# Layer 1 of a two-layer graph attention kernel: probabilities transposed by DMA, AV in fp16 parts two steps later, x rows kept in a ring

### What does this kernel compute?

```python
h = jnp.maximum(_layernorm(x, axis=-1), 0.0)
x = x + _L1_gnn_ref(h, adj, L1_gnn_Wq, L1_gnn_Wk, L1_gnn_Wv, L1_gnn_Wo, L1_gnn_bo)

def _L1_gnn_ref(x, adjacency_mask, Wq, Wk, Wv, Wo, bo):   # 4 heads of 64
    q = split_heads(x @ Wq)
    k = split_heads(x @ Wk)
    v = split_heads(x @ Wv)
    sim = jnp.einsum('bhid,bhjd->bhij', q, k) * scale
    sim = jnp.where(adjacency_mask[:, None, :, :], sim, neg)
    attn = jax.nn.softmax(sim, axis=-1)
    out = jnp.einsum('bhij,bhjd->bhid', attn, v)
    out = out.transpose(0, 2, 1, 3).reshape(x.shape[0], x.shape[1], INNER)
    return out @ Wo + bo
```

### What does the change do?

The probabilities are multiplied by 2^14 and split into fp16 parts (high on ScalarE, low on VectorE), and one DMA transposes both parts into a ring of four. TensorE's fp32 transposes and ScalarE's copy of them are gone. V is kept in fp16 parts as well, and AV is three fp16 products per head; AV of graph n-2 and the output projection of graph n-4 are done in step n, and the results of AV have two buffers. The x rows stay in a ring of 20 graphs from the layer norm to the residual, so the second load of each is gone. The low part of h moves from VectorE to GpSimd, and the factors of the layer norm are made for four graphs at a time instead of two. The order of work on every engine is set anew.

```diff
...
-        v_sb = sb("v_sb", [P, 2, QUAD, INNER])
+        v_hi = sb("v_hi", [P, 2, QUAD, INNER], F16)
+        v_lo = sb("v_lo", [P, 2, QUAD, INNER], F16)
         hT = sb("hT", [P, 2, 2 * KT, QUAD * P], F16)
         h16 = sb("h16", [P, 2, 2 * D], F16)
         xg = prepared["xg"]
+        ring = prepared["room"][:, 0:RING * D].rearrange("p (r n) -> p r n", r=RING)
         h32 = sb("h32", [P, 2, D])
...
-        npT = sb("npT", [P, HB, P])
-        aT_hi = sb("aT_hi", [P, PAIRS1, P], F16)
-        aT_lo = sb("aT_lo", [P, PAIRS1, P], F16)
+        p16 = sb("p16", [P, 2, 2, HB, P], F16)
+        pT = sb("pT", [P, 4, 2 * HB, P], F16)
+        aT_hi = sb("aT_hi", [P, 2, PAIRS1, P], F16)
+        aT_lo = sb("aT_lo", [P, 2, PAIRS1, P], F16)
         xres = sb("xres", [P, 2, D])
...
+
+            return (first_loaded[i], 16) if i < QUAD else (x_loaded[i % (2 * QUAD)], 16 * ((i - QUAD) // (2 * QUAD) + 1))
 
         block = ctx.enter_context(nc.Block())
 
         @block.sync
         def _(sp):
-            for n in range(2):
-                sp.dma_start(mask_u8[:, n], adjt[n]).then_inc(mask_loaded[n], 16)
...
-
             def load_x(i):
-                sp.wait_ge(relu_done, count(i - QUAD + 1))
-                sp.dma_start(xg[:, i % QUAD], x1[i]).then_inc(x_loaded[i % QUAD], 16)
-
-            def load_residual(i):
-                sp.wait_ge(out_done, count(i - 1))
-                sp.dma_start(xres[:, i % 2], x1[i]).then_inc(xres_loaded[i % 2], 16)
+                if i >= 2 * QUAD:
+                    sp.wait_ge(relu_done, count(i - 2 * QUAD + 1))
+                if i >= RING + QUAD:
+                    sp.wait_ge(res_ready, count(i - RING + 1))
+                sp.dma_start(row(i), x1[i]).then_inc(row_loaded(i)[0], 16)
 
             def store(i):
                 sp.wait_ge(out_done, count(i + 1))
...
 
-            for i in range(2 * QUAD):
+            def transpose_p(n):
+                sp.wait_ge(plo_done, count(n + 1))
+                if n >= 4:
+                    sp.wait_ge(av_ready, count(n - 3))
+                sp.dma_start_transpose(pT[:, n % 4], p16[:, n % 2].rearrange("p s h n -> p (s h n)")).then_inc(
+                    pT_loaded[n % 2], 16)
...
+            for n in range(2):
+                sp.dma_start(mask_u8[:, n], adjt[n]).then_inc(mask_loaded[n], 16)
+            sp.dma_start(bo_rows[:], bo.partition_broadcast(P)).then_inc(bo_loaded, 16)
+            for i in range(2 * QUAD + 1):
                 transpose_h(i)
-            load_residual(0)
-            transpose_h(2 * QUAD)
-            load_x(3 * QUAD)
+                if i + 2 * QUAD == RING - QUAD:
+                    sp.wait_ge(prep_lo, 4)
+                load_x(i + 2 * QUAD)
             for n in range(B):
                 t = n // QUAD
-                if n + 9 < B:
+                first = n + 9 < B and (n + 9) % QUAD
+                if first:
                     transpose_h(n + 9)
-                if n + 13 < B:
-                    load_x(n + 13)
+                transpose_p(n)
+                if n + 9 < B and not first:
+                    transpose_h(n + 9)
+                if n + 17 < B:
+                    load_x(n + 17)
                 if n % QUAD == 0 and t + 2 < GROUPS:
                     sp.wait_ge(mask_ready, count(t + 1))
                     sp.dma_start(mask_u8[:, t % 2], adjt[t + 2]).then_inc(mask_loaded[t % 2], 16)
-                if n + 1 < B:
-                    load_residual(n + 1)
-                if n:
-                    store(n - 1)
-            store(B - 1)
+                if n >= 5:
+                    store(n - 5)
+            for i in range(B - 5, B):
...
-            def factors(i, width):
-                layer_norm_factors(nc, pool, bn_done, ln_chain, i, width, ln_st, consts)
-
+            def factors(i):
+                layer_norm_factors(nc, pool, bn_done, ln_chain, i, QUAD, ln_st, consts)
+
+            def h_low(i):
+                pool.wait_ge(hhi_done, count(i + 1))
+                nc.gpsimd.tensor_tensor(h16[:, i % 2, D:], h32[:, i % 2], h16[:, i % 2, 0:D],
+                                        ALU.subtract).then_inc(hlo_done, 1)
+
+            def add_bias(i):
+                loaded, value = row_loaded(i)
+                pool.wait_ge(loaded, value)
+                pool.wait_ge(out_done, count(i - 1))
+                nc.gpsimd.tensor_tensor(xres[:, i % 2], row(i), bo_rows[:], ALU.add).then_inc(res_ready, 1)
+
+            factors(QUAD)
             convert_mask(0)
-            factors(QUAD, QUAD)
-            factors(2 * QUAD, 2)
+            pool.wait_ge(hlo_done, count(QUAD))
+            for j in range(QUAD):
+                h_low(QUAD + j)
+            factors(2 * QUAD)
+            h_low(2 * QUAD)
             pool.wait_ge(bo_loaded, 16)
             for n in range(B):
-                if n % 2 == 0 and n + 10 < B:
-                    factors(n + 10, 2)
-                if n % QUAD == 1 and n // QUAD + 1 < GROUPS:
+                if n + 9 < B:
+                    h_low(n + 9)
+                if n >= 3:
+                    add_bias(n - 3)
+                if n % QUAD == 1 and n + 11 < B:
+                    factors(n + 11)
+                if n % QUAD == 2 and n // QUAD + 1 < GROUPS:
                     convert_mask(n // QUAD + 1)
-                pool.wait_ge(xres_loaded[n % 2], 16 * (n // 2 + 1))
-                nc.gpsimd.tensor_tensor(xres[:, n % 2], xres[:, n % 2], bo_rows[:], ALU.add).then_inc(res_ready, 1)
+            for i in range(B - 3, B):
+                add_bias(i)
 
         @block.scalar
         def _(act):
@@ -1093,10 +1131,10 @@
                 act.sem_inc(s, BASE)
 
...
                     nc.scalar.activation(k_sb[:, g % 2, c // 2], ps_pj[0][:], ACT.Copy, scale=unscale["k"]).then_inc(k_done, 1)
+
+            def v_high(i):
+                act.wait_ge(vp_ready, count(i + 1))
+                if i >= 2 * QUAD:
+                    act.wait_ge(av_ready, count(i - 2 * QUAD + 1))
+                nc.scalar.copy(v_hi[:, i // QUAD % 2, i % QUAD], ps_pj[1][:, 0:INNER]).then_inc(vhi_done, 1)
 
...
-            def npT_copy(n):
-                act.wait_ge(pt_ready, count(n + 1))
-                act.wait_ge(av_ready, count(n))
-                nc.scalar.copy(npT[:], ps_pt[:].rearrange("p (h n) -> p h n", h=HB)).then_inc(npT_done, 1)
+            def p_high(n):
+                act.wait_ge(np_done, count(n + 1))
+                act.wait_ge(pT_loaded[n % 2], 16 * (n // 2))
+                nc.scalar.activation(p16[:, n % 2, 0], nprobs[:], ACT.Copy, scale=F16_SCALE).then_inc(phi_done, 1)
 
             def aT_high(n):
                 act.wait_ge(av_ready, count(n + 1))
-                act.wait_ge(o_ready, count(n))
-                nc.scalar.copy(aT_hi[:], ps_av[:, 0:PAIRS1 * P].rearrange("p (k n) -> p k n", k=PAIRS1)).then_inc(ahi_done, 1)
+                act.wait_ge(o_ready, count(n - 1))
+                nc.scalar.activation(aT_hi[:, n % 2], ps_av[:, 0:PAIRS1 * P].rearrange("p (k n) -> p k n", k=PAIRS1), ACT.Copy,
+                                     scale=1.0 / F16_SCALE).then_inc(ahi_done, 1)
 
...
             for n in range(B):
                 if n + QUAD < B:
                     qk_copy(n + QUAD)
-                npT_copy(n)
-                if n + 1 < B:
-                    exps(n + 1)
-                aT_high(n)
                 if n + 10 < B:
                     relu(n + 10)
                     h_high(n + 10)
+                if n + 1 < B:
+                    exps(n + 1)
+                if n + QUAD < B:
+                    v_high(n + QUAD)
+                if n >= 2:
+                    aT_high(n - 2)
+                if n + 1 < B:
+                    p_high(n + 1)
+            aT_high(B - 2)
+            aT_high(B - 1)
...
-            def v_copy(i):
-                dve.wait_ge(vp_ready, count(i + 1))
-                nc.vector.tensor_copy(v_sb[:, i // QUAD % 2, i % QUAD], ps_pj[1][:, 0:INNER]).then_inc(v_done, 1)
+            def v_low(i):
+                dve.wait_ge(vhi_done, count(i + 1))
+                at = (slice(None), i // QUAD % 2, i % QUAD)
+                nc.vector.tensor_tensor(v_lo[at], ps_pj[1][:, 0:INNER], v_hi[at], ALU.subtract).then_inc(vlo_done, 1)
 
...
@@ -1187,14 +1243,18 @@
                 dve.wait_ge(exp_done, count(n + 1))
                 nc.vector.reciprocal(rec[:], zsum[:, n % 2]).then_inc(rec_done, 1)
                 dve.wait_ge(rec_done, count(n + 1))
-                dve.wait_ge(pt_ready, count(n))
                 nc.vector.tensor_tensor(nprobs[:], probs[:], rec[:].unsqueeze(2).to_broadcast([P, HB, P]),
                                         ALU.mult).then_inc(np_done, 1)
 
+            def p_low(n):
+                dve.wait_ge(phi_done, count(n + 1))
+                nc.vector.scalar_tensor_tensor(p16[:, n % 2, 1], nprobs[:], F16_SCALE, p16[:, n % 2, 0], ALU.mult,
+                                               ALU.subtract).then_inc(plo_done, 1)
+
             def aT_low(n):
```

(187 more changed lines are left out.)

### What does the profiler show before the change?

One profiled execution on the slowest core, in us unless ns is written; L12 is line 12 of the kernel. 1 busy time (PEld: TensorE's weight loads), 2 busy tenths in 40 slices (PEclk: granted clock), 3 DMA queues, 4 the chain that ended last, 5 costly groups with the idle time before them and its releaser, 6 DMA issues. The chain is left out here.

```text
span 2787.1 us, 62486 instructions
## 1 busy us (share of the span) xinstructions
PE 2678.5 (96%) x20883; PEld 1472.3 (53%) x20886; DVE 2006.2 (72%) x6356; ACT 1717.9 (62%) x4891; POOL 1365.4 (49%) x3186
## 2 busy tenths in 40 slices
PE   6899999999999999999999999759999999999997
PEld 3355555555555555555555555435555555555553
DVE  4587777777777778777777777657767667676664
ACT  3466666666666666666666666546666666666663
POOL 1355455455455555545545544325554554455541
PEclk8999999999999999999999999779999999999998
DMA  4257677767756766766776675655665556565652
GB/s 135 54 123 149 146 135 142 143 134 139 156 130 134 151 139 131 145 148 130 140 151 135 135 155 114 151 119 147 155 154 153 154 148 151 150 154 143 166 128 64
DMA packets 827599, 385.32 MB, mean 138 GB/s; under 512 B 724368, under 2 KB 725904, under 8 KB 827280
## 3 DMA queue, kind: packets, MB, share of 16 engines
q1 hardware_dynamic: 827280, 381.33, 61.6%
HBM read 146.32 MB, written 67.11 MB: 77 GB/s over the span
## 5 line engine op out<-in xcount | busy, mean ns | idle before, releaser
L523 ACT ACTIVATE probs<-probs,negmax 128x128 f32<-128x128 f32 x1024 | 398.2, 390 | 470.7 <-DVE negmax L119 470.7
L435 POOL TENSOR_TENSOR o_sb<-o_sb,xres 128x512 f32<-128x512 f32 x128 | 162.7, 1271 | 505.1 <-DVE o_sb L662 500.2
L161 PE MATMUL ps_pj<-wm_hi,hT 128*128 128x512 f16 x1024 | 328.2, 382 | 21.7 <-DVE wm_lo L687 15.3
L161 PE MATMUL ps_pj<-wv_hi,hT 128*128 128x512 f16 x1024 | 326.7, 380 | 0.0
L161 PE MATMUL ps_pj<-hT,wk_hi 128*128 128x512 f16 x1024 | 305.8, 380 | 0.0
L161 PE MATMUL ps_pj<-hT,wq_hi 128*128 128x512 f16 x1024 | 304.5, 379 | 0.0
L1119 ACT ACTIVATE l_probs<-l_probs,l_negmax 128x128 f32<-128x128 f32 x512 | 199.1, 390 | 149.9 <-DVE l_negmax L119 149.9
L119 DVE CUSTOM_DVE_ANT_0 probs<-ps_sc,mask 128x128 f32<-128x128 f32 x1024 | 235.4, 285 | 42.2 <-PE ps_sc L850 42.2
L1088 POOL TENSOR_TENSOR l_xres<-l_xres,l_bo_rows 128x512 f32<-128x512 f32 x128 | 171.5, 1340 | 149.1 <-DMA l_xres<-x_scratch 149.1
L644 DVE SCALAR_TENSOR_TENSOR c<-cprobs,c 128x512 f16<-128x512 f32 x256 | 182.9, 714 | 82.2 <-ACT c L530 81.9
L530 ACT ACTIVATE c<-cprobs 128x512 f16<-128x512 f32 x256 | 160.3, 626 | 120.0 <-DVE cprobs L638 115.3
(11 more groups left out here) (192 smaller groups left out, 6657.8 us busy)
## 6 DMA issues: line engine op xcount, KB each, us to landing
xg<-in_x SPq DMA_DIRECT2D x128, 256.0 KB, 3.3
xres<-in_x SPq DMA_DIRECT2D x128, 256.0 KB, 3.2
x_scratch<-o_sb SPq DMA_DIRECT2D x128, 256.0 KB, 2.4
xg<-x_scratch SPq DMA_DIRECT2D x128, 256.0 KB, 3.0
l_xres<-x_scratch SPq DMA_DIRECT2D x128, 256.0 KB, 3.4
out<-l_o_sb SPq DMA_DIRECT2D x128, 256.0 KB, 3.6
cpT<-c SPq DMA_TRANSPOSE x256, 3.2
mask_u<-in_adj SPq DMA_DIRECT2D x32, 64.0 KB, 2.4
```

Of the source, the lines that this page charges most:

```text
L161: last = pe.matmul(out, a(kt), b(kt), start=(n == 0), stop=(n == 3 * kts - 1))
L435: nc.gpsimd.tensor_tensor(o_sb[:, j % 2], o_sb[:, j % 2], xres[:, j % 2], ALU.add).then_inc(res_done, 1)
L523: last = nc.scalar.activation(probs[:, i], probs[:, i], ACT.Exp, bias=negmax[:, u % 2, i:i + 1], scale=-1.0, accum_out=zsum[:, u % 4, hh:h ...
```

### How long did it take before?

| | before |
|---|---|
| time, median of 3 runs | 2787.01 us (2786.87 to 2789.63) |
| the profiled execution: time, span | 2790.43 us, 2787.1 us |
| granted TensorE clock, mean | 0.978 |
| whole span, busy: PE, DVE, ACT, POOL | 96%, 72%, 62%, 49% |
| layer 1, 2200 to 2700 us, busy of 500 us: PE, DVE, ACT, POOL | 500.00, 347.45, 319.28, 252.44 us |
| the same stretch: granted clock, DMA share | 1.00, 0.59 |
| one step there (a graph) | 7.08 us |
| VectorE pass of 128x512, mean there: normalise (L1191), low part of h (L1172), residual (L1203) | 692, 829, 751 ns |
| VectorE copy of V (L1177), low part of AV's result (L1196) | 425, 417 ns |
| ScalarE pass of 128x512: copy of the transposed probabilities (L1126), high part of h (L1104) | 586, 618 ns |
| DMA transpose of h in layer 1, issue to landing, median | 3.1 us |

### What was predicted before the run?

TensorE was taken to bound layer 1; 0.53 + 0.15 = 0.68 us off 7.08 gives 6.40 us a step, 85 us over about 125 steady graphs, less 10 us given back: 2712 us, range 2690 to 2750.

### Faster or slower?

Run time went down by 2.5%.

| | before | after |
|---|---|---|
| time, median | 2786.94 us (4 runs) | 2716.36 us (2715.56 to 2719.11, 4 runs) |
| ratio to before, 95% interval | | 0.9747, [0.973, 0.9763] |
| span of the profiled execution | 2787.1 us | 2714.8 us |
| mean granted TensorE clock | 0.978 | 0.979 |
| layer 1, one steady step | 7.08 us | 6.51 us |

The account below looks back on a forecast made before the run.

Parts of the forecast that it names:

- What bounds layer 1: Layer 1, steady stretch: TensorE never stops at full clock, so a graph costs what its instructions cost, 7.08 us.
- the transposes: Layer 1, TensorE: the probability transposes hold 0.53 us a graph, and the change takes all of it away.
- AV: Layer 1, TensorE: AV falls from 0.60 us in fp32 to 0.45 as twelve fp16 matmuls, 0.65 if they do not overlap.
- The next limit: Layer 1: the loop of VectorE and ScalarE comes to 5.8 us a graph, under the 6.4 us step but close.
- The way to slower: Layer 1: wide GpSimd passes stretch four or five VectorE passes by 0.44 us; loop 7.6 us a graph, time 2850 us.
- What was to be given back: Whole kernel: 10 us lost to steps where the loop or a late transpose wins, a longer start and the drain.

### Why was the prediction right, and where it missed?

- **What bounds layer 1.** The prediction said that in the steady stretch TensorE alone sets the step, since it never stops at full clock. This held: four dead fp32 transposes, which wait for nothing, put back into each step of the changed kernel, lengthened every steady step by 0.43 us, from 6.51 to 6.94, and the time from 2716.36 to 2767.23 us.
- **The main cause.** TensorE lost 0.57 us of work a graph in layer 1: 0.43 us of fp32 transposes, now done by DMA, and 0.14 us of AV. In 120 steps, from graph 4 to graph 124, that makes 68.4 us of the 72.3 us by which the spans differ. The trace has 68.5 there, for two small things cancel: about 1.5 us of waits are new, and graph 118 to 124 gained 2.0 us more than 0.57 a step, which a kernel without the new path of the probabilities gained too. That kernel, with the probabilities, V and AV as before but the ring of x rows, the low part of h on GpSimd and the layer norm's factors by four graphs kept, took 2784.74 us, ratio 0.9992, [0.9983, 1.0001], at 7.08 us a step.
- **The term that was too large: the transposes.** The prediction took 0.53 us for them, the distance from their first matmul to the first score matmul. It contains a pause of 0.10 us ahead of the score matmuls, which use 64 rows of the array, and this pause stays when the transposes go. Put back as dead work they again stood 0.53 us ahead of the scores and lengthened the step by 0.43. And in the changed kernel the last output projection starts at 2410.11, one follows the other there every 0.215 us, and the scores start at 2410.42 and not at 2410.33. The chain of waits of the kernel before had the right number, 0.44 us. The prediction's sum came to 6.40 us a step and the run to 6.51: 0.11 us, 14 us over 125 steps. The Trainium skill, "TensorEngine Tiling (Array Packing)", section Key Properties, says that changing the tiling mode drains the TensorE; the pause of 0.10 us ahead of the 64-row scores agrees with it.
- **AV.** The prediction put twelve fp16 matmuls at 0.45 us if those that write alternate halves of the output overlap, and at 0.65 if not; measured 0.46. In the trace the two of a pair start 0.003 us apart and a pair follows every 0.056 us, so the low number was right and for the reason given. The same section of the Trainium skill says that different tiles can run their weight loads and matmuls in parallel; these starts agree. With the same matmuls ordered half by half AV took 0.59 us and the kernel 2732.72 us. The halves still overlap in that order, the second starting 0.14 us after the first, so no run shows the price without overlap. What the prediction did not see is that the fp32 matmuls of the kernel before overlap in the same way (pairs 0.007 us apart).
- **The next limit.** The loop of VectorE and ScalarE, from one graph's row maxima to the next's, was put at 5.8 us, under the step but close. The trace shows 5.52 us without and 6.16 us with wide GpSimd passes beside it. With the low part of h put back on VectorE the kernel took 2740.8 us and 27 of 114 steps grew, up to 8.02 us. The way in which a late loop reaches TensorE was not in the prediction: each of the 27 is the wait of a group's first scores for ScalarE's copy of K, which stands behind the loop's work in ScalarE's queue.
- **The way to slower.** Four or five VectorE passes, each stretched by 0.44 us, were to make the kernel slower. (The two figures named for it, 1.15 and 0.83 us, differ by 0.32.) This did not come: normalising took 772 ns on average (692 before), the low part of the probabilities 759 and the residual 749 (751 before). In the loop of 6.16 us two passes were stretched, by 0.36 and 0.29 us.
- **What was to be given back.** The prediction gave back 10 us for late transposes, a longer start and a drain with a DMA in its chain. The start cost 1.6 us more, all waits between graph 4 and 118 came to about 1.5 us (743.6 less 114 steps of 6.51), and the time behind the last scores grew by 4.5 us. But the last three steps, without Q, K and V projections, where the engines wait for each other, became 9.8 us shorter. By the order of the code the transposes, AV and output projection of a graph no longer stand in the loop of the next one's scores there; that this is the cause is argued and not shown. The ends together gained some 4 us.
- **So** the predicted time of 2712 us came within 4.4 us of 2716.36 partly by luck, through two misses of opposite sign: 14 us too much in the steady steps, and 10 us given back that were not taken.

### What carries over to other kernels?

Where an engine is busy in every slice at full clock, a change is worth what it takes off that engine's queue in a step, and unloading the others or DMA is worth nothing until they are the limit; it may still be what keeps them from becoming it, so check their loop against the new and shorter step, and look for the one hand-over, here the copy of K once in four graphs, by which a late loop reaches the busy engine. Take what a group of matmuls costs from the chain of waits or from a step with and without it, not from the distance to the next group, which may hold a pause that belongs to the next one. Order matmuls of 64 weight columns so that neighbours write different halves of the output: both halves then start together.

### What did the runs show of the hardware?

- Twelve fp16 matmuls with 128 rows, 64 weight columns and 128 moving columns: 0.46 us with alternating output halves, 0.59 us half by half, the pause of 0.10 us behind them included. Within a half they follow every 0.056 us in either order. Four fp32 matmuls of the same shape, eight pieces in the trace, in pairs on both halves: 0.59 us.
- Between full-width matmuls and the groups with 64 rows or 64 weight columns there is a pause of about 0.10 us, on the way in and on the way out.
- Four fp32 transposes of 128x128 cost 0.43 us of TensorE, whether they wait for another engine (kernel before, 0.44 in the chain of waits) or for nothing.
- A DMA transpose of 128x1024 fp16 took 2.9 us (probabilities) and 3.8 us (h, 3.1 before) from issue to landing at a DMA share of 0.75. Two steps between the transpose and its use were ample: from 2200 to 2650 us the profile puts 10 pauses ahead of AV's weight loads down to it, 2.1 us in all, each as long as the 59 that it puts down to "issue" (0.2 us).
- Beside wide GpSimd passes a VectorE pass of 128x512 with both inputs in SBUF took 0.98 to 1.05 us in place of 0.69 (changed kernel, 2406 to 2412 us). The low part of V (128x256), which has one input in PSUM, stayed at 0.41 us beside one.
